# Two steps of a bit search moved ahead of a loop over experts, and their shares in the loop redistributed

## What was changed

Steps 0 and 1 of the second search are made ahead of the loop on all three engines, around the third triple's ranks and rows. TensorE waits for step 0 to be settled before it writes the third triple's rows, and for these rows to be read before it totals step 1. The operation that prepares the search's data (`odd`) moves ahead with them. In the loop, experts 0 and 3 have two steps and experts 1, 2 and 4 to 9 have three; the search still ends in turn 9. The masks of group 2 move from ahead of the loop to the end of turn 0.

```diff
--- before.py
+++ after.py
@@ -1445,12 +1445,12 @@
     PLACE_BANK = (2, 3, 0, 1, 0)
     IN_LOOP = {1: 2, 10: 3, 13: 4}
 
-    ROUNDS = 3
+    ROUND_AT = (2, 4, 7, 10, 12, 15, 18, 21, 24, 27, BITS)
     UNREAD_TO = 14
 
     def rounds_of(e):
 
-        return range(min(e * ROUNDS, BITS), min((e + 1) * ROUNDS, BITS))
+        return range(ROUND_AT[e], ROUND_AT[e + 1]) if e + 1 < len(ROUND_AT) else range(0)
 
     def total_at(h):
 
@@ -1689,10 +1689,14 @@
         unread(2, 1)
         rows_before(2)
         turn(0)
+        totals(range(0, 1))
         unread(2, 1)
+        pe.wait_ge(cand_ok[1], 2)
         rows(2)
         up(0)
         turn(1)
+        pe.wait_ge(row_v, FIRST_TRIPLES)
+        totals(range(1, 2))
         for e in range(NE):
             down(e)
             totals(rounds_of(e)[0:1])
@@ -1841,6 +1845,9 @@
         reach(1)
         find_rows(1)
         choose(1)
+        dve.tensor_scalar(odd[:, 1, :].bitcast(I32), probT[:, HC + SPLIT:2 * HC].bitcast(I32), 1, None, ALU.bitwise_or
+                          ).then_inc(odd_later, 1)
+        later_count(range(0, 1))
         reach(2)
 
         def copy_x(e):
@@ -1860,14 +1867,13 @@
             last.then_inc(y_v, 1)
 
         copy_x(0)
+        later_settle(range(0, 1))
         find_rows(2)
-        find_over(2)
-        find_ties(2)
+        later_count(range(1, 2))
         copy_x(1)
-        dve.tensor_scalar(odd[:, 1, :].bitcast(I32), probT[:, HC + SPLIT:2 * HC].bitcast(I32), 1, None, ALU.bitwise_or
-                          ).then_inc(odd_later, 1)
+        later_settle(range(1, 2))
         for e in range(NE):
-            first, second, third = (rounds_of(e)[j:j + 1] for j in range(ROUNDS))
+            first, second, third = (rounds_of(e)[j:j + 1] for j in range(3))
             later_count(first)
             weigh(e)
             later_settle(first)
@@ -1883,7 +1889,7 @@
             if e in IN_LOOP:
                 choose(IN_LOOP[e])
             later_settle(third)
-            if e > 0 and e + 1 in IN_LOOP:
+            if e + 1 in IN_LOOP:
                 find_over(IN_LOOP[e + 1])
                 find_ties(IN_LOOP[e + 1])
 
@@ -1953,11 +1959,13 @@
         keep_ranks(1)
         keep_sums(1)
         find_rows(1)
+        act.wait_ge(odd_later, 1)
+        later_count(range(0, 1))
         keep_ranks(2)
         find_rows(2)
+        later_count(range(1, 2))
         act.wait_ge(ones_set, 2)
         silu(0)
-        act.wait_ge(odd_later, 1)
         for e in range(NE):
             later_count(rounds_of(e)[0:1])
             if e in TRIPLE_AT:
```

## The program it belongs to

```python
h = xf @ W_router + b_router
Sm = jax.nn.softmax(h, axis=-1)
G_ek, idx_ek = jax.lax.top_k(Sm.T, k)            # 32 experts, k = 256 of 8192 tokens
tokens = xf[idx_ek]
up = jnp.einsum('gjkh,ghf->gjkf', tok_g, W_up) + b_up[:, None, None, :]
act = jax.nn.silu(up).reshape(E, k, D_FF)
Eout = jnp.einsum('ekf,efh->ekh', act, W_down) + b_down[:, None, :]
y = zeros.at[idx_ek.reshape(-1)].add((G_ek[..., None] * Eout).reshape(-1, H))
```

## Baseline

| | |
|---|---|
| median of 3 runs | 1215.2 us |
| the profiled execution | 1213.63 us |
| its span in the trace | 1211.8 us |
| busy: TensorE matmul, VectorE, ScalarE, GpSimd | 87%, 67%, 56%, 59% |
| granted TensorE clock, mean | 0.937 of full |

### One profiled run, no edit

How to read it: one execution, slowest core, us unless ns; L and a number is a source line. 1 busy time by engine, 2 the same in 40 slices (tenths; PEclk the granted TensorE clock), 3 DMA queues, 4 the chain that set the end, 5 groups by cost and what they waited for, 6 DMA issues and landing times. The chain is left out here.

```text
span 1211.8 us, 23223 instructions
## 1 busy us (share of the span) xinstructions
PE 1054.7 (87%) x7548; PEld 942.9 (78%) x7550; DVE 811.5 (67%) x2640; ACT 675.2 (56%) x1742; POOL 715.5 (59%) x1074
## 2 busy tenths in 40 slices
PE   5699999999999999999999999999993367788662
PEld 4589998998998998999899899998893135666551
DVE  5467687777776877867687777777665877664220
ACT  1446756666656666666576666756653544533220
POOL 6656675676376557646754764444334036777885
PEclk9889999999999999999999999999997568889886
DMA  3110010010010101001110100000002013444442
GB/s 108 31 34 14 23 38 23 25 30 25 10 44 17 34 26 34 27 10 32 29 31 11 47 25 17 12 10 21 12 10 68 14 33 63 73 77 89 82 68 29
DMA packets 49084, 42.63 MB, mean 35 GB/s; under 512 B 6728, under 2 KB 44488, under 8 KB 48840
## 3 DMA queue, kind: packets, MB, share of 16 engines
q0 software_dynamic: 18432, 22.04, 9.9%
q1 hardware_dynamic: 30536, 19.13, 5.2%
HBM read 27.51 MB, written 13.63 MB: 34 GB/s over the span
## 5 line engine op out<-in xcount | busy, mean ns | idle before, releaser
L666 PE MATMUL mixed<-v,pT 128*128 128x131 f32 x2560 | 317.9, 276 | 0.7 <-DVE o L940 0.7
L666 PEld LDWEIGHTS mixed<-v,pT 128*128 128x128 f32 x2560 | 301.0, 190 | 1.0 <-issue 1.0
L933 DVE TENSOR_REDUCE neg_max<-scores 128x1 f32<-128x1024 f32 (+1 forms) x192 | 199.8, 1040 | 59.9 <-PE scores L449 58.8
L1189 POOL DMA_INDIRECT gram<-in_emb,ids x192 | 192.5, 1003 | 67.7 <-issue 49.6
L1116 ACT ACTIVATE probs<-scores,neg_max 128x1024 f32<-128x1024 f32 (+1 forms) x192 | 186.3, 970 | 13.7 <-DVE neg_max L933 13.5
L1125 ACT ACTIVATE pT<-turned 128x512 f32<-128x512 f32 x220 | 131.0, 595 | 80.3 <-PE turned L647 79.6
L647 PE MATMUL turned<-con,probs 128*128 128x128 f32 x880 | 125.7, 274 | 3.1 <-DVE v L841 1.2
L2015 POOL DMA_INDIRECT out_h<-yw,slots x64 | 102.7, 1605 | 37.5 <-issue 19.6
L1233 POOL TENSOR_TENSOR var_eps<-var_eps,mv 128x3 f32<-128x3 f32 x64 | 12.5, 196 | 186.9 <-DVE mv L948 185.5
L647 PEld LDWEIGHTS turned<-con,probs 128*128 128x128 f32 x880 | 102.7, 141 | 14.6 <-ACT probs L1116 5.3
L2006 POOL DMA_INDIRECT xg<-token_table,slots x64 | 64.5, 1008 | 67.0 <-DVE slots L1837 48.4
(11 more groups left out here) (349 smaller groups left out, 2522.1 us busy)
## 6 DMA issues: line engine op xcount, KB each, us to landing
wd<-in_w_down SPq DMA_DIRECT2D x32, 171.0 KB
token_table<-w SPq DMA_DIRECT2D x16, 320.0 KB, 2.4
out_h<-h SPq DMA_DIRECT2D x16, 256.0 KB, 2.3
gram<-in_emb,ids POOLq DMA_INDIRECT x192, 2.6
wu<-in_w_up SPq DMA_DIRECT2D x8, 170.5 KB, 4.1
w<-in_weights SPq DMA_DIRECT2D x1, 1174.0 KB, 7.4
xg<-token_table,slots POOLq DMA_INDIRECT x64, 3.0
out_h<-yw,slots POOLq DMA_INDIRECT x64
```

The costliest lines, as they stand in the source:

```text
L666: last = pe.matmul(mixed[:, 0:C + 3], pT[:, n % 2, j * P:(j + 1) * P], vals[:, 0:C + 3], start=(j == 0), stop=(last_half and j == half * 4 ...
L933: dve.tensor_reduce(neg_max[:, n % 4:n % 4 + 1], scores[:, (n % 2) * S:(n % 2) * S + width], AX_X, ALU.max, negate=True).then_inc(maxed, 1)
L1189: pool.indirect_dma_start(gram[:, t % 4, g, :], None, emb[g], bass.IndirectOffsetOnAxis(ap=ids[:, s, t, g:g + 1], axis=0)).then_inc(gather ...
```

## Forecast, written ahead of the run

GpSimd's packed gathers and scatters set the end; early it waits on VectorE's counts and TensorE's totals. 1215.2, less 1.2 to 1.8 at the fourth expert and about 0.3 in the first: 1213.4 us, 8 in 10 between 1210.2 and 1217.2.

## On the chip

Change in run time: -0.47%.

The changed kernel takes 1209.32 us (median of five runs, 1208.72 to 1209.90), against 1215.08 us (five runs, 1213.67 to 1216.96) for the kernel before: a ratio of 0.9953, with a 95% interval of 0.9938 to 0.9967, so 5.8 us less. The profiled executions, 1213.63 and 1209.74 us, are only 3.9 us apart: the first is as fast as the fastest of the five runs of before, the second next to the slowest of its five.

What follows compares the result with a forecast made beforehand.

Steps and rivals of the forecast that it cites:

- within 0.2%: The outcome band around the kernel before's 1215.2 us, given chance 0.42, against 0.37 for faster and 0.21 for slower.
- Where time counts: Experts' loop: GpSimd sets the end late; a saving counts if it reaches the scatters up to about the tenth expert.
- The price of a step, 1.2 to 1.8 us: Fourth expert, one search step fewer: about 1.2 us off, 1.8 at most, from count start to next down matmuls.
- the clock as scatter: TensorE's clock adds scatter either way: twelve down matmuls took 2.77 us at 1004.11 and 1.45 at 1039.34.
- the way to a slower kernel: TensorE starved ahead of the loop, one more expert's matmuls at the lower clock, about 1.3 us each: 1218 us; slower 0.21.
- The start 1 to 2 us later: Ahead of the loop: first weighted rows 1 to 2 us later, from row matmuls' waits and ScalarE's second count.
- the first turn even: First expert: one step fewer against group 2's masks, two 0.71 us compares and an addition for a 0.75 us count.
- the second expert's scatter within 1 us: GpSimd's second scatter stays within 1 us of its old place, as TensorE no longer holds its down matmuls for a third step.
- 1 us was forecast: Third triple's row matmuls, ahead of the loop: waiting for the copy of x and a settling, an estimated 1 us.
- 0.3 was forecast for the first turn: Term of the sum: about 0.3 us less in the first expert's turn.

## Afterwards

### Why the prediction was wrong

**The measured outcome and its main cause.** The time fell from 1215.08 to 1209.32 us; 1213.4 was forecast, with 1210.2 to 1217.2 as the range and "within 0.2%" as likeliest. The gain comes from the search step taken out of the fourth expert's turn (turn 3 of the loop), where VectorE's and ScalarE's counts had kept TensorE waiting before it could add them up (the step's total). More of it comes from TensorE's clock than from the step's own time. From the fourth to the eleventh expert's scatter the kernel before took 51.6 us and the changed kernel 46.9. The unchanged kernel with eight more matmuls whose result nobody reads, put into TensorE's wait ahead of that step's total, took 48.7: 2.9 of the 4.7 us came with no step removed, only with the clock. Its time was 1210.86 us beside 1213.65 for the unchanged kernel (2.8 us less by the medians, 2.2 by the ratio of 0.9982).

The times of the changed kernel and two variants of it point the same way. With the step put back into the fourth turn, and taken from the tenth instead, it took 1212.57 us beside 1208.86, so 3.7 us more; with the step back and its wait filled as above it took 1210.03 us, 2.5 less again. By the ratios these are 3.0 and 1.8 us.

**Where time counts: right.** The prediction said that GpSimd's indirect DMAs set the end late in the loop and that a saving must reach the scatters up to about the tenth expert. From the first gather, the eleventh expert's scatter starts 3.28 us earlier in the changed kernel's profile than before, and the last 3.31 us. (The two rows that it read for 6.4 us per expert are 6.46 us apart.)

**The price of a step, 1.2 to 1.8 us: about right, but not the whole of what it does.** Between the two kernels in which the clock stayed full behind turn 3, the filled unchanged one and the changed one, the stretch from the fourth to the fifth expert's scatter fell from 9.06 to 7.17 us, 1.9 us for the step. By time, the changed kernel with the step back and its wait filled is 1.2 us slower (1210.03 against 1208.86 us), which is not clear of the noise; its clock was not the same throughout either (0.57 from 1038 to 1042 us, where the changed kernel's was full). What was left out is what the wait did to the matmuls behind it. In the kernel before TensorE stood idle for 1.76 us ahead of the third total in turn 3, the granted clock went from 1.00 to 0.50 (1.2 GHz) at 1027 us, and the down and up matmuls (the second and the first layer of two experts) took 2.34 and 2.30 us; in the changed kernel, where the down matmuls no longer stand behind a total, 1.50 and 1.53. The low stretches behind the seventh and tenth experts shrank as well: the clock from 1046 to 1055 us was 0.62 before and 0.81 after, from 1066 to 1076 it was 0.66 and 1.00. The filled unchanged kernel has the same clocks as the changed one in these stretches.

**The failed step: the clock as scatter.** The prediction said that "TensorE's clock adds scatter either way", and gave it no term; it priced the clock only for the way to a slower kernel. It had the down matmuls' 2.77 and 1.45 us in hand, but did not ask which wait of TensorE came ahead of the long one, or whether the change took such a wait away. It took one away, and the missing term was 2.2 to 2.9 us by the unchanged kernel with its wait filled, more than the step's own price. A clock that falls in one run and not in another is scatter; one that falls behind a wait that the change removes is part of the change.

The Trainium skill, page "TensorE: Matmul & The Clock Gate", section "HAM oscillation — how this bites in real kernels", describes a kernel whose matmuls come in short bursts between waits for DMA, so that the clock falls in each wait and each burst starts at half rate. The traces agree in kind, with a wait for a count in place of a DMA: 1.76 us idle and 2.34 us for twelve matmuls behind it, 0.89 us idle and 1.58.

**The start 1 to 2 us later, the first turn even, the second expert's scatter within 1 us: about right, and different from run to run.** From the first gather, the third triple's row matmuls start 0.71 us later (7.21 us against 6.50; 1 us was forecast), the first weighting 1.30 us later (13.29 against 11.99), the first scatter 0.36 us later and the second expert's 0.35 us earlier. By the fourth expert's scatter the changed kernel is 1.44 us late (38.31 against 36.87 us); its clock was 0.57 from 1004 to 1016 us. In a second profile of it, with 0.86 there, the second expert's scatter is 1.09 us earlier than in the kernel before and the fourth's 1.18 us earlier. So this part of the sum has no fixed sign. With two steps ahead, turn 0 at two and the other dropped step in turn 9, so that turn 3 keeps three, the kernel took 1212.57 against 1213.47 us, 0.9 us less; 0.3 was forecast for the first turn. Making the masks in the first turn instead of ahead of the loop showed no gain when done alone (ratio 1.0003), as assumed.

**The way to a slower kernel** was starvation of TensorE ahead of the loop. It exists: in a kernel with two steps ahead and three in each of turns 0 to 8, one profile had a clock of 0.57 from 992 to 1004 us. In a kernel with the same instructions up to turn 3 another profile had 0.98 there, and the second expert's scatter came 3.8 us sooner. The median of the first gained nothing (1214.38 us). The changed kernel's first profile has low stretches too, from about 992 to 996 and from 1005 to 1016 us, and they go with the 1.44 us that it is late by the fourth expert's scatter; turn 3 and what follows gave back more.

**What stays open.** In the profiles of the changed kernel with the step put back, without and with the filled wait, only 0.5 us of the difference lies behind the fourth expert's scatter; the rest arose ahead of it, where the instructions are the same. So the 2.5 us between their medians are not traced, while the 2.9 us in the unchanged kernel are. The changed kernel gains 4.6 us in the later runs and 5.8 in the first comparison; most of the difference goes with the kernel before, which was slower in those five runs (1215.1 us) than in the 77 others (1213.4 to 1213.7). And unread matmuls in turn 3 gained nothing in the median of that kernel with three steps in turns 0 to 8; its runs spread over 9 us, and no run parts its two turns.

### What to carry to other kernels

Where small matmuls in a chain wait for other engines, price a wait of TensorE twice: once for itself, and once for the matmuls behind it if the granted clock falls there. Look in the trace for the idle time just ahead of each stretch at 0.50, and ask of every change which of them it adds or removes. To tell the two prices apart, fill the wait with matmuls whose result nobody reads: here that alone made the unchanged kernel 2.2 to 2.8 us faster, and it is cheaper to try than moving the work. And before two profiles are compared behind a change, check that they agree ahead of it.

### What the runs showed of the hardware

In the fourth expert's turn, halving TensorE's idle time ahead of the down matmuls with unread ones (1.76 to 0.89 us) was enough to keep the clock at 1.00 from 1026 to 1032 us, where it was 0.72. The slow stretch avoided at 1027 us also changed those at 1047 and 1068 us, 20 and 40 us later: the next one was half as long (0.81 in place of 0.62 from 1046 to 1055 us), the last did not occur (1.00 in place of 0.66 from 1066 to 1076), although the instructions there are the same in the filled kernel and in the one before. The same instructions ran at 0.57 in one profile and at 0.98 in another from 992 to 1004 us, and were 3.8 us apart by the second expert's scatter. Within one kernel the time mostly, but not always, follows the mean granted clock of the run: the 34 runs of the kernel before in one comparison range from 1211.2 us (0.938) to 1216.2 us (0.932), with a correlation of -0.81; in 20 others it was only -0.14. One profile of each kernel is thus not enough to read a difference of 3 us.
